# Moving ScalarE's silu sessions and three TensorE steps within a state-space unit

### Which function is being tuned?

```python
xz = x @ in_w.T
xc, z = jnp.split(xz, 2, axis=-1)
xct = jnp.transpose(xc, (0, 2, 1))
xct = lax.conv_general_dilated(xct, conv_w, (1,), [(D_CONV - 1, 0)], ...) + conv_b[None, :, None]
xc = jax.nn.silu(jnp.transpose(xct, (0, 2, 1)))
x_dbl = xc @ xp_w.T
dt, Bm, Cm = ...                      # slices of x_dbl: 8, 16, 16 columns
delta = jax.nn.softplus(dt @ dtp_w.T + dtp_b)
A = -jnp.exp(A_log)

def step(h, inp):
    u_t, d_t, B_t, C_t = inp
    dA = jnp.exp(d_t[..., None] * A)
    h = dA * h + (d_t * u_t)[..., None] * B_t[:, None, :]
    y = jnp.sum(h * C_t[:, None, :], axis=-1)
    return (h, y)
_, ys = lax.scan(step, h0, xs)
y = jnp.transpose(ys, (1, 0, 2)) + xc * Dskip
y = y * jax.nn.silu(z)
return y @ out_w.T
```

### What does the change do?

In ScalarE's program, the single session at the end of state 6 (silu of the next unit's u, silu of this unit's z, table load) becomes two sessions, each between the two decays of a state: z's in state 3, u's in state 7. In TensorE's, the last state of the unit before is summed in state 2 instead of state 3, and the u projection, the output products and the two step-size projections each move back by one state.

```diff
+    Z_AT, U_AT = 3, 7
...
                 for n in range(NST):
                     spread_c(NST * q + n)
-                    if NST * q + n >= LATE + 1:
+                    if NST * q + n >= LATE + 1 and n != LATE:
                         reduce(NST * q + n - LATE - 1)
+                    if q >= 1 and n == LATE - 1:
+                        reduce(NST * q - 1)
                     if more:
                         if n < 4:
                             convolve(q + 1, n // 2, n % 2)
-                        if n == 5:
+                        if n == 6:
                             project_u(q + 1)
-                    if n == 6 and q >= 1:
+                    if n == 7 and q >= 1:
                         out(q - 1)
                     if more:
-                        if n in (7, 8):
-                            project_dt(q + 1, n - 7)
+                        if n in (8, 9):
+                            project_dt(q + 1, n - 8)
...
                 for h in range(HALVES):
                     i = 2 * (NST * q + n) + h
+                    if h == 1 and n == Z_AT:
+                        silu_z(q)
+                        nc.scalar.preload_act_table_set(LN_AND_EXP)
+                    if h == 1 and n == U_AT and q + 1 < UNITS:
+                        silu_u(q + 1)
+                        nc.scalar.preload_act_table_set(LN_AND_EXP)
                     act.wait_ge(scanned, i - DECAYS + 1 + LEAD)
...
-                    if n == 6:
-                        if more:
-                            silu_u(q + 1)
-                        silu_z(q)
-                        nc.scalar.preload_act_table_set(LN_AND_EXP)
```

### What does the profiler show before the change?

How to read it: one execution, slowest core, us unless ns; L and a number is a source line. 1 busy time by engine, 2 the same in 40 slices (tenths; PEclk the granted TensorE clock), 3 DMA queues, 4 the chain that set the end, 5 groups by cost and what they waited for, 6 DMA issues and landing times. The chain is left out here.

```text
span 5555.9 us, 79423 instructions
## 1 busy us (share of the span) xinstructions
PE 4805.1 (86%) x24074; PEld 2652.4 (48%) x24074; DVE 4214.6 (76%) x6665; ACT 3086.3 (56%) x5278; POOL 3267.4 (59%) x2333
## 2 busy tenths in 40 slices
PE   6889898988888898999887999976997799986997
PEld 2333333333333353435444555544885355543886
DVE  5999999999999685047765888866885566666885
ACT  6666666666666465245644777842332577752331
POOL 6898989898988453125434444445434555646343
PEclk8999999999999999999988999978998899987998
DMA  3233333432222000100002333203663444412665
GB/s 113 85 120 131 124 128 126 133 103 89 88 89 88 1 1 30 62 0 1 1 11 69 93 87 96 69 30 108 196 192 124 95 98 96 101 29 88 191 196 181
DMA packets 226585, 508.26 MB, mean 91 GB/s; under 512 B 32656, under 2 KB 90384, under 8 KB 214544
## 3 DMA queue, kind: packets, MB, share of 16 engines
q1 hardware_dynamic: 207056, 464.92, 27.3%
q0 software_dynamic: 18176, 37.79, 1.9%
q10 hardware_dynamic: 960, 0.79, 0.1%
HBM read 381.73 MB, written 121.63 MB: 91 GB/s over the span
## 5 line engine op out<-in xcount | busy, mean ns | idle before, releaser
L557 POOL TENSOR_TENSOR mamba_bu<-mamba_du,mamba_b_all 128x1024 f32<-128x1024 f32 x512 | 1197.1, 2358 | 173.4 <-PE psum L651 145.2
L829 DVE TENSOR_TENSOR_SCAN mamba_bu<-psum,mamba_bu 128x512 f32<-128x512 f32 x1024 | 1188.9, 1204 | 67.3 <-ACT psum L761 33.2
L651 PE MATMUL psum<-mamba_bu,consts 128*128 128x512 f32 x2048 | 961.2, 592 | 0.0
L761 ACT ACTIVATE psum<-mamba_delta,A 128x510 f32<-128x510 f32 x1024 | 682.8, 683 | 374.1 <-DVE mamba_bu L829 361.0
L2051 POOL DMA_INDIRECT results<-ffn_moe_y_rows,ffn_moe_row_of x312 | 302.1, 968 | 484.5 <-DVE ffn_moe_y_rows L2208 398.8
L2143 ACT ACTIVATE ffn_moe_act<-ffn_moe_act 128x512 f32<-128x512 f32 x344 | 216.8, 630 | 610.9 <-DVE ffn_moe_act L2172 610.9
L651 PEld LDWEIGHTS psum<-mamba_bu,consts 128*128 128x128 f32 x2048 | 391.3, 191 | 343.5 <-issue 325.5
L835 DVE TENSOR_TENSOR mamba_bu<-mamba_bu,psum 128x1024 f32<-128x1024 f32 x448 | 536.0, 1196 | 2.7 <-PE psum L636 0.5
L2607 POOL TENSOR_TENSOR loc_q_bd<-loc_q_max,weights_l1a 128x512 fp32r<-128x512 f32 x256 | 275.1, 1103 | 358.9 <-DVE loc_q_max L2863 358.9
L2607 POOL TENSOR_TENSOR cau_q_bd<-cau_q_max,weights_l1b 128x512 fp32r<-128x512 f32 x256 | 258.2, 1040 | 243.7 <-DVE cau_q_max L2863 166.9
L2854 DVE TENSOR_REDUCE cau_top<-psum 128x2 f32<-128x512 f32 (+1 forms) x384 | 258.6, 691 | 185.4 <-PE psum L2677 168.4
(11 more groups left out here) (444 smaller groups left out, 11271.3 us busy)
## 6 DMA issues: line engine op xcount, KB each, us to landing
mamba_b_all<-b_rows SPq DMA_DIRECT2D x256, 512.0 KB, 3.6
ffn_moe_w_gu<-gate_up_parts SPq DMA_DIRECT2D x78, 1024.0 KB, 5.2
pairs<-empty_rows SPq DMA_DIRECT2D x16, 2112.0 KB, 10.4
ffn_moe_got<-pairs SPq DMA_DIRECT2D x78, 264.0 KB, 3.0
ffn_moe_w_down<-in_l_moe SPq DMA_DIRECT2D x78, 256.0 KB, 2.6
mamba_c_rows<-b_rows SPq DMA_DIRECT2D x32, 512.0 KB, 3.9
qk_rows<-loc_qk SPq DMA_DIRECT2D x16, 1024.0 KB, 7.7
ffn_moe_back<-results SPq DMA_DIRECT2D x32, 512.0 KB, 4.5
```

The costliest lines, as they stand in the source:

```text
L557: nc.gpsimd.tensor_tensor(bu[:, J % BU, :, :], du[:, q % 2, :, :], b, ALU.mult).then_inc(bu_ready, 1)
L651: last = nc.tensor.matmul(ysum[:, h, :], mem.ident, bu[:, J % BU, h, :], start=False, stop=(n == NST - 1), skip_group_check=True)
L761: nc.scalar.activation(by_seq(dA[i % DECAYS])[:, :, 1:S], by_seq(delta[:, q % 2, h, :])[:, :, 1:S], ACT.Exp, scale=mem.A[:, q % 2, h * NST ...
L829: nc.vector.tensor_tensor_scan(bu[:, J % BU, h, :], dA[i % DECAYS], bu[:, J % BU, h, :], 0.0, ALU.mult, ALU.add).then_inc(scanned, 1)
```

### How fast was the old version?

| what | value |
|---|---|
| median of 3 runs | 5561.59 us |
| profiled execution | 5557.73 us, span 5555.9 us |
| busy in 1000 to 1900 us (state-space stage): VectorE | 842.39 of 900 us |
| TensorE there | 782.85 us, granted clock 0.99 |
| GpSimd, ScalarE there | 763.03 us, 565.45 us |
| one silu session (at 1038.30 us) | table load 1.28, silu of u 1.06, silu of z 1.04, table load 1.28 us |

### What happened to the run time?

The edit cost 0.54% of the run time.

The changed kernel takes 5590.45 us (median of 5 runs, 5584.26 to 5599.29) against 5561.59 us before: 28.9 us more, ratio 1.0054, 95% interval 1.0039 to 1.0068. Slower by about half a per cent.

The account below looks back on a forecast made before the run. VectorE sets the pace in the state-space stage, but TensorE is full there too. Per unit -1.08 - 0.49 + 1.7 + 0.5 + 0.05 = +0.7 us, about +21 us over 31 units: 5582 us, 8 times in 10 between 5550 and 5615.

Parts of the forecast that it names:

- main cause: State-space stage, state 3: the sum moved ahead of its spread on a full TensorE makes the weighing start about 1.7 us late.
- the 0.5 us a unit for the spread of state 8: TensorE, states 6 to 8: u projection and output products both precede this spread, making it about 0.5 us late.
- the 0.05 us for ScalarE behind the step size: Step-size projection, a state later, holds up ScalarE: perhaps 0.1 us more, entered in the unit's sum as 0.05 us.
- The expected gain: VectorE's waits for a decay behind the double silu session and before the gating both go: 1.08 + 0.49 us a unit.
- The second squeeze: TensorE between the spreads of states 6 and 8: about 0.5 us late, perhaps 0.1 us more through the step size.
- The way to the faster side: Spreads still reach VectorE in time; only the gain is left, 49 us, 5513 us; faster by over 0.3%: 0.15.

### Why was the prediction right?

The time forecast was 5582 us, slower by about 21 us; it is 5590.45 us, slower by 28.9 us. Direction and main cause held; two small terms were too small. They are the 0.5 us a unit for the spread of state 8 and the 0.05 us for ScalarE behind the step size.

- **The main cause.** The sum of a unit's last state was moved ahead of the spread of state 3's row of C, on a TensorE that is full from state 0 to state 4, so that the weighing which reads the spread waits 1.66 us in 29 of 31 units and 1.31 and 1.00 us in the other two (50.9 us with 0.48 us elsewhere; predicted 1.7 us). Moving this sum alone in the kernel before made it 17 us slower (5582.43 against 5565.47 us) with the same 50.8 us of waits. Putting it back in the changed kernel gave 5558.2 us. Keeping it and all the rest, but issuing the 0.38 us spread ahead of it, gave 5538.03 us, 52 us less than the changed kernel.
- **Why a slot later was a slot too late.** TensorE's matmuls run in the order of its list. In the trace of the changed kernel the spread could have run from 1044.89 on, when the last weighing ahead of it had read its bank, but it stood behind two sums and half a convolution until 1050.76. The Trainium skill, "PSUM — Partial Sum Buffer", section "Engine vs sequencer instructions", says that matmuls start and complete in program order. The trace agrees: the spread runs directly behind the work issued from 1045.61 on, and in the kernel that lists it ahead of that work it runs ahead of it (1018.01 against 1018.23).
- **The expected gain came.** One silu between the two decays of a state holds up nothing in the changed kernel: the wait of 33.2 us for decays is 5.9 us, of which 5.0 are the step size's and 0.88 two single waits. The gating's waits of 0.49 us are gone, 21.9 to 7.4 us. The prediction had 1.08 + 0.49 us a unit for these, and the trace before has 1.07 and 0.49 (the 1.04 that the prediction also names is 33.2 over 32, with two shorter waits in it).
- **The second squeeze, right in kind, small in size.** The u projection and the output products both stood ahead of state 8's spread: forecast 0.5 us, with no working given, measured 0.59 us. The step size, a state later, delays the decays of states 11 and 12: counted as 0.05 us in the sum, measured 0.17 us at the scan of state 11, and about 0.12 us at that of state 12, which starts at 1021.28 where the weighing ahead of it ends at 1021.16. The profile names no releaser for the second; that it is the second half of the step size is read from the timeline, and no run isolates it. With these waits the unit is 1.66 + 0.59 + 0.17 + 0.12 - 1.07 - 0.49 = 0.98 us longer, where the forecast had 0.7 us. Measured from a step of one unit to the same step of the next it is 55.70 us (the late weighings at 995.47 and 1051.17) against 54.75 before (the gatings at 979.93 and 1034.68), 0.95 us more, which makes 29 us in 31 units where the forecast had 21 us.
- **The two squeezes aren't alike.** State 3's is order: with its spread issued ahead of the two sums its wait vanishes, and of the 1.66 us only 0.17 come back, as a wait for the decay behind the session of u in state 7. State 8's is an amount of work: with the output products moved behind that spread, the kernel took 5593.49 us, as the waits turned up at states 9 and 11 (0.32 + 0.43 us for 0.59 + 0.17). With its spread early on top of state 3's, 5540.95 against 5538.03 us. TensorE's list up to the step size, and ScalarE's copy behind it, is what ends last there. Neither of these two orders gave back the 0.59 us at state 8, which the trace alone hadn't told. A kernel with the step size ahead of the output products was not run.
- **The way to the faster side that wasn't.** It was that the matmuls' modelled ends are late and the spreads still reach VectorE in time (5513 us). The wait in the trace after is 1.66 us against 1.7 from the modelled ends, and the weighing starts at 1051.17, 0.03 us after the modelled end of its spread (1051.14): here the modelled ends were good enough to count with.
- **Table loads.** Each unit has two more, 1.28 us each. In the changed kernel they cost nothing: no wait that comes back in each unit stands behind a session, as ScalarE had 0.42 and 1.55 us of idle time ahead of the decays of a state in which it does nothing else. They are not free at any pace: with the spread of state 3 issued early, the scan behind the session of u waits 0.17 us in 30 units, 5 us in all. The Trainium skill, "ScalarE: Activation LUTs", section "What ACT_TABLE_LOAD costs", gives 1283 ns for the load and about 1380 ns more for a drain, 2.66 us a switch. The load agrees; the drain doesn't show here: in the rows below, load, silu, load and the next decay follow one another within 0.02 us. By that page of the Trainium skill a session would be some 2 x 2.66 + 1.06 = 6.4 us, an estimate, and here it took 3.66 us from 1041.16 to 1044.82.

ScalarE's session in state 3 of the changed kernel, from the timeline:

```profile
1041.16 1.28 ACT L727 ACT_TABLE_LOAD   x1
...
1042.45 1.06 ACT L727 ACTIVATE mamba_z<-mamba_z 128x1024 f32<-128x1024 f32 x1
1043.52 1.28 ACT L765 ACT_TABLE_LOAD   x1
...
1044.82 0.69 ACT L770 ACTIVATE psum<-mamba_delta,A 128x510 f32<-128x510 f32 x1
```

Not isolated by a run: what the two sessions bring alone, with every step of TensorE at its old state. The u projection needs the later silu of u, so the steps had to move with it.

### What carries over to other kernels?

Where an engine that is not the pacemaker works through its list without idle time, the question for each step moved is what stands behind it in that list and when the pacemaker reads that, not when the moved step itself is wanted: add the moved step's length to the next hand-over and subtract the slack there, which was about 0 us at state 3. Put short producers for the pacemaker (a spread of 0.38 us) ahead of long work that is wanted later (sums and convolutions of 1.7 us). That gave 52 us at state 3 and nothing at state 8, where the work behind the spread was wanted nearly as soon. And when a wait is removed, look for the next reader of the same list before counting the gain: with the output products behind state 8's spread, its 0.59 us came back whole, one and three states later.

### What did the runs show that was not expected?

- Moving the 2.6 us of output products by one state changed the kernel by nothing measurable (5593.49 against 5590.45 us), though it emptied the wait it was aimed at; the idle time before weighings fell from 68.5 to 60.6 us and that before scans rose from 43.3 to 51.4 us.
- A delay of VectorE repaid part of itself: with the sum moved alone, the 1.66 us at state 3 came with 0.5 us less of waiting behind the double silu session (17.7 us instead of 33.2 over 32), since ScalarE's time there comes from a convolution on TensorE that had not moved (3.77 us of waiting for it in both kernels).
- A wait put down to "remote" (17.6 us over 30) was a matmul whose record was missing; the kernel with the last sum put back shows the same wait of 0.59 us in 30 units (18.1 us over 31 with one other), with its cause, the spread.
- With state 3's spread early, ScalarE's session of u became what the scan in state 7 waits for (0.17 us in 30 units): a second session that held up nothing at the slower pace.
